# A graph layer with attention and mixture-of-experts on one core: element loads, a clear, five copies and the link computation change engine or place

## The chip, the cores and the metric

One core of a Trainium2 chip runs the whole kernel in one launch. The metric is the device time of that launch in microseconds (us). The engines are TensorE (PE in the profile, with its weight loads as PEld), VectorE (DVE), ScalarE (ACT), GpSimd (POOL) and SyncE (SP, which here only issues DMAs). SPq in a row means the queue of SP.

## What is computed

The reference takes 3125 nodes with 256 features, 50000 directed edges sorted by target, and the weights of a graph attention layer and of a mixture of six experts:

```
xn = layernorm(x)
Q, K, V = xn@Wq+bq, xn@Wk+bk, xn@Wv+bv        # 8 heads of 32
s = sum(Q*K, per head) / sqrt(32)
alpha = leaky_relu(s[src] + s[dst])           # edges and a loop per node
attn = softmax of alpha over each dst, times V[src], summed per dst
h = batch_norm(xn + attn@Wo+bo);  h = batch_norm(h + relu(h@W1+b1)@W2+b2)
x = x + h
x = x + top-2 of 6 experts (three dense layers each) of layernorm(x)
```

## The kernel before, in words

The program is a row of phases; each phase is one block, and the next block starts when all engines are through with the last one.

**Planning** (`plan_steps`, L263 to L466) is what the change touches most. Edges are cut into 391 tiles of 128, nodes into 25 windows of 128. A step is one pair of an edge tile and a node window; there are 26 batches of 16 steps, 416 in all. Planning finds each step's tile and window, then picks each step's edges out by matrix products with one-hot columns.

- SP waits for VectorE's fills of the index tiles (`pads`), then issues six loads of `src` and `dst` (L331 to L333), then eight loads that fetch one element of each tile into `prevI` and `nextI` (L340, L343; four each, 96 to 98 elements of 4 bytes), then `x` in one transfer of 3072 rows (L344) and its last 53 rows in another (L346), then six transfers of weights and biases (L348, L350). `idx_in` counts the first fourteen, `x_in` the two of `x`.
- GpSimd makes six iotas and the identity, and clears `home`, the sums of the edge steps, 128 partitions by 7072 floats (L362).
- VectorE fills constants (L380 to L397), waits for all of `idx_in`, converts the indices (L399 to L402), computes for each tile when it starts (L409), waits for TensorE's count (L411), makes the one-hot columns `sel` (L413) and signals TensorE (L415). Then it waits for `x_in` and takes mean and variance of 25 node windows (L423, L426, L428).
- TensorE makes four products of eight matmuls each (L465), in the order: targets `dst`, the 96 columns around each tile, targets shifted by one, sources `src`. `selected` counts them.
- VectorE copies the first product into `dst` (L430) and makes `negRel` (L431); copies three parts of the second (`prev`, `first`, `final`, L434 to L436); from them it makes the tables `link`, `linked`, `through` and `throughBack` (L438 to L447, rows of 416 on 8 partitions); compares the third product with `dst` into `isLast` (L450); copies the fourth into `srcI` (L452); last it takes the reciprocal of ScalarE's square root (L370, L454). All of this stands in VectorE's own program order.

**Projection** (`project_nodes`, L123) follows: 25 windows, each normalized by ScalarE (L177), transposed and multiplied by TensorE (L242, L251), biased by VectorE (L229) and stored into a table in DRAM (L154). Its first instructions are VectorE's L218 and L219.

**Edge steps** (`run_steps`, L484) follow. GpSimd issues 416 indirect gathers from that table, one per step (L600), up to three batches ahead of their use; from the fourth batch on it waits for `home_done`. The head of the block has, for seven groups of four batches, ScalarE spread the targets, TensorE transpose them, VectorE compare neighbours (L740) and scale the result into `edge` (L742). At the end of this loop VectorE waits for ScalarE's `edge_ready` and raises `start`, which lets SP issue one load of V rows (L607). Then batch 0 is prepared: ScalarE makes one-hot tiles (L644, L647), copies the gathered scores (L655) and the transposed ones (L659); VectorE's next instruction is the first scan (L762), which waits for L659. Each later batch waits at L655 for all sixteen of its gathers.

**The rest** (merging, two feed-forward products with batch norms, routing, experts) is not touched.

## Time and profile before

| | us |
|---|---|
| median of 3 runs | 1114.01 (1113.73 to 1114.73) |
| time of the profiled execution | 1117.18 |
| span in its profile | 1115.5 |

| engine | busy us | share of the span |
|---|---|---|
| TensorE | 826.7 | 74% |
| VectorE | 696.6 | 62% |
| ScalarE | 507.4 | 45% |
| GpSimd | 559.2 | 50% |

Planning runs from 0 to 40.2 us, the projection from there to about 119, the edge steps from there to about 660, the rest to the end. A row of a timeline gives start, duration, engine, line, operation and tiles, a count where like instructions follow each other, and in brackets how long the engine had been idle and what ended that. Busy time says nothing of who waits for whom; the waits and the timeline do.

### The profile page before, as it was taken

To read this page: it belongs to the slowest core of one execution; us is meant where nothing else is said; L and a number is where in the kernel's file an instruction comes from. 1 tells how busy PE (TensorE), PEld (TensorE's weight loads), DVE (VectorE), ACT (ScalarE), POOL (GpSimd) and SP (SyncE) were. 2 spreads that over 40 slices of the span, in tenths; PEclk is the share of its full clock that TensorE was granted. 3 is DMA by queue.
4 is the path that set the end of the run, shared out by engine and by line. 5 is a ranking of instruction groups with operands and counts; after the bars stand their busy time and mean duration, and the time that the engine had idled before them with its cause. 6 is when DMAs were issued, how large, how long until landed. Compare 5 with 4: busy or idle time off the path is not lost. (4 is left out here: it accounts for less than half of the span.)

```text
span 1115.5 us, 14868 instructions
## 1 busy us (share of the span) xinstructions
PE 826.7 (74%) x3686; PEld 533.6 (48%) x3686; DVE 696.6 (62%) x1797; ACT 507.4 (45%) x1260; POOL 559.2 (50%) x591
## 2 busy tenths in 40 slices
PE   4599448678777777877767774889968269999950
PEld 2366234344444454544434442434455158888840
DVE  7666438778788787887877878832265822222226
ACT  0233566566575665666656621121136324444410
POOL 2011577777777777777777703100000047777720
PEclk9799659988899888898998986989969579999985
DMA  5011664444344344434333300090002012333348
GB/s 172 10 48 48 155 206 111 108 109 108 108 109 110 109 108 108 110 109 109 108 108 109 108 14 1 0 313 1 0 20 99 1 54 94 93 95 95 92 126 264
DMA packets 66872, 107.35 MB, mean 96 GB/s; under 512 B 16473, under 2 KB 49262, under 8 KB 66798
## 3 DMA queue, kind: packets, MB, share of 16 engines
q0 software_dynamic: 25728, 71.99, 23.2%
q1 hardware_dynamic: 41070, 34.50, 9.8%
q8 instruction: 31, 0.51, 0.2%
q14 instruction: 43, 0.35, 0.1%
HBM read 88.73 MB, written 17.72 MB: 95 GB/s over the span
## 5 line engine op out<-in xcount | busy, mean ns | idle before, releaser
L600 POOL DMA_INDIRECT steps_rows<-node_table,plan_step_srcI x416 | 396.5, 953 | 135.5 <-issue 124.6
L970 PE MATMUL steps_psHome<-steps_rows,steps_hotHome 128*128 128x272 f32 x832 | 309.0, 485 | 62.8 <-DVE edges_home L756 31.2
L756 DVE TENSOR_TENSOR edges_home<-edges_home,steps_psHome 128x272 f32 x416 | 179.9, 432 | 95.1 <-PE steps_psHome L970 69.8
L970 PEld LDWEIGHTS steps_psHome<-steps_rows,steps_hotHome 128*128 128x128 f32 x832 | 154.5, 219 | 147.7 <-DVE edges_home L756 80.5
L644 ACT ACTIVATE steps_away<-plan_iota,plan_negRel 128x128 bf16<-128x128 f32 x416 | 132.0, 390 | 0.0
L835 DVE TENSOR_TENSOR steps_rows<-steps_rows,steps_psExp 128x1024 f32<-128x1024 f32 x104 | 126.2, 1214 | 0.3 <-ACT steps_psExp L671 0.3
L1759 POOL DMA_INDIRECT experts_xg<-x_rows,dense_gatherI x60 | 68.1, 1136 | 94.6 <-POOLq L1938 76.7
L679 ACT CAST steps_hotHome<-steps_hot 128x512 f32<-128x512 bf16 x104 | 64.2, 617 | 65.0 <-PE steps_psHome L970 65.0
L1766 POOL DMA_INDIRECT expert_rows<-experts_zo,dense_scatterI x60 | 59.6, 993 | 35.7 <-DVE experts_zo L1820 25.7
L251 PE MATMUL project_psQKV<-nodes_wqkv,project_xnT_ring 128*128 128x512 f32 (+1 forms) x200 | 71.2, 501 | 0.0
L1820 DVE TENSOR_TENSOR experts_zo<-experts_psE,dense_eb 128x256 f32<-128x256 f32 x60 | 25.5, 424 | 66.5 <-PE experts_psE L1876 66.5
L647 ACT ACTIVATE steps_hot<-steps_away 128x512 bf16<-128x512 bf16 x104 | 65.5, 630 | 3.3
L665 ACT COPY steps_hotT<-steps_psHot 128x512 bf16<-128x512 bf16 x104 | 55.7, 586 | 21.9 <-PE steps_psHot L927 21.9
L1812 DVE COPY experts_wbuf<-dense_ew 128x1028 f32 x30 | 20.8, 697 | 67.7 <-ACT experts_h L1793 67.0
L1793 ACT ACTIVATE experts_h<-experts_psB,experts_wbuf 128x256 f32<-128x256 f32 x60 | 28.5, 474 | 70.6 <-PE experts_psB L1865 70.6
L1865 PE MATMUL experts_psA<-experts_xgT,experts_wbuf 128*128 128x256 f32 x240 | 58.6, 388 | 0.8 <-ACT experts_xgT L1784 0.8
L1876 PE MATMUL experts_psE<-dense_ew,experts_h 128*128 x240 | 57.0, 381 | 0.7 <-ACT experts_h L1793 0.7
L1865 PE MATMUL experts_psB<-experts_h,experts_wbuf 128*128 128x256 f32 x240 | 56.9, 380 | 0.0
L920 PE MATMUL steps_psJoin<-all_ident,steps_ss 128*128 128x128 f32 x26 | 9.7, 372 | 63.4 <-ACT steps_ss L655 63.4
L165 POOL COPY all_xnT<-project_xnT_ring 128x256 f32 (+1 forms) x25 | 10.3, 413 | 91.9 <-ACT project_xnT_ring L185 91.9
L1251 PE MATMUL ffn_psF<-all_xnT,all_w 128*128 (+2 forms) x112 | 47.2, 576 | 5.5 <-DVE all_xnT L1279 5.5
L1239 ACT ACTIVATE ffn_hidden<-ffn_psF,all_b 128x512 f32<-128x512 f32 (+1 forms) x28 | 17.7, 633 | 71.9 <-PE ffn_psF L1251 71.5
(307 smaller groups left out, 1296.3 us busy)
## 6 DMA issues: line engine op xcount, KB each, us to landing
steps_rows<-node_table,plan_step_srcI POOLq DMA_INDIRECT x416, 2.8
experts_z<-expert_rows SPq DMA_DIRECT2D x12, 512.0 KB, 8.7
node_table<-project_qkv SPq DMA_DIRECT2D x25, 132.0 KB, 1.7
edges_x_rows<-node_table SPq DMA_DIRECT2D x1, 3200.0 KB
edges_x_rows<-in_x_dram SPq DMA_DIRECT2D x1, 3072.0 KB
dense_xN<-in_x_dram SPq DMA_DIRECT2D x1, 3072.0 KB
dense_ew<-in_L_ffn_expert_w_dram SPq DMA_DIRECT2D x4, 768.0 KB
x_rows<-route_x SPq DMA_DIRECT2D x6, 512.0 KB, 2.9
```

The source lines that it names most:

```text
L251: last = nc.tensor.matmul(psQKV[k][:, lo:hi], xnT_ring[:, k, c * P:(c + 1) * P], wqkv[:, c, lo:hi], start=(c == 0), stop=(c == DC - 1))
L600: pool.indirect_dma_start(rows[b % RING][:, s, 0:ROW], None, io["table"], bass.IndirectOffsetOnAxis(plan["srcI"][:, b * SB + s:b * SB + s ...
L644: last = nc.scalar.activation(away[:, g % 2, s, :], plan["iota"][:], ACT.Abs, bias=plan["negRel"][:, bass.ds(x * SB + g * G + s, 1)])
L647: nc.scalar.activation(hot16[:, k, g, :, :], away[:, g % 2, :, :], ACT.Relu, bias=1.0, scale=-1.0).then_inc(hot_ready, 1)
L679: nc.scalar.copy(hotHome[:, g % 2, :, :], hot16[:, k, g, :, :]).then_inc(home_hot_ready, 1)
L756: nc.vector.tensor_tensor(h, h, psHome[(k * SB + s) % BANKS][:, 0:HOME], ALU.add).then_inc(home_added, 1)
L835: nc.vector.tensor_tensor(v, v, ex, ALU.mult).then_inc(msg_ready, 1)
L970: nc.tensor.matmul(psHome[(k * SB + s) % BANKS][:, 0:HOME], hotHome[:, s // G % 2, s % G, :], rows[k][:, s, :], start=True, stop=True).the ...
L1759: pool.indirect_dma_start(xg[:, i % GRING, b, :], None, io["x2"], bass.IndirectOffsetOnAxis(gatherI[:, col:col + 1], 0)).then_inc(gathered ...
L1766: pool.indirect_dma_start(io["mixed"], bass.IndirectOffsetOnAxis(scatterI[:, col:col + 1], 0), zo[:, i % 2, b, :], None).then_inc(zo_out[i ...
L1865: last = nc.tensor.matmul(ps[o][:, 0:S], wbuf[:, i % 2, lo:lo + P], src[:, i % 2, c, :], start=(c == 0), stop=(c == DC - 1))
L1876: last = nc.tensor.matmul(psE[b][:, 0:D], h2[:, i % 2, c, b * P:(b + 1) * P], ew3[:, bass.ds(e, 1), c, :].rearrange("p a n -> p (a n)"), s ...
```

## The change

- The eight element loads go from SP's queue to ScalarE's; each queue issues its own.
- On SP, `x` comes right behind the six index loads, its last 53 rows first, as 48 and 5 rows; `x_in` now counts three transfers.
- GpSimd no longer clears `home`; it fills one zero column (its first instruction), and ScalarE copies that column, broadcast, over the 7072 columns of `home`, behind its element loads.
- TensorE's order becomes `dst`, `src`, around, shifted.
- ScalarE copies the products of `dst`, around (three parts) and shifted out of PSUM; VectorE copies only `srcI`.
- The link tables and the comparison of `isLast` are computed by VectorE at the end of the loop in the head of the edge steps, behind L742 and before `start`. They use four fewer tiles, with `prev`, `first`, `final` and `opens` kept in `plan`.

```
@@ plan_steps, SP @@
-        ends = ...; starts = ...
-            for c in range(TCH):
-                sp.dma_start(prevI[...], ends[lo - 1:hi - 1, :]).then_inc(idx_in, 16)
-            for c in range(TCH):
-                sp.dma_start(nextI[...], starts[lo:hi, :]).then_inc(idx_in, 16)
+        sp.wait_ge(x_pad, 1)
+        for lo, hi in ((0, NTAIL // 16 * 16), (NTAIL // 16 * 16, NTAIL)):
+            sp.dma_start(xN[lo:hi, NT - 1, :], io["x"][(NT - 1) * P + lo:(NT - 1) * P + hi, :]).then_inc(x_in, 16)
         sp.dma_start(xN[:, 0:NT - 1, :], ...).then_inc(x_in, 16)
-        sp.wait_ge(x_pad, 1)
-        sp.dma_start(xN[0:NTAIL, NT - 1, :], io["x"][(NT - 1) * P:N, :]).then_inc(x_in, 16)
@@ GpSimd @@
+        nc.gpsimd.memset(zero[:], 0.0).then_inc(zero_ready, 1)
         ...
-        nc.gpsimd.memset(home[:], 0.0)
@@ ScalarE @@
+        act.wait_ge(pads, 4)
+        ends = ...; starts = ...
+            ...
+        act.wait_ge(zero_ready, 1)
+        nc.scalar.copy(flat, bcast(zero[:, 0:1], [P, (NT + 1) * HOME]))
+        act.wait_ge(selected, 1)
+        nc.scalar.copy(dst[:], psSel[0][:, 0:STEPS]).then_inc(dst_kept, 1)
         act.wait_ge(var_ready, 1)
         nc.scalar.activation(xstd[:], xvar[:], ACT.Sqrt).then_inc(std_ready, 1)
+        act.wait_ge(selected, 3)
+        for n, name in enumerate(("prev", "first", "final")):
+            nc.scalar.copy(plan[name][:], psSel[2][n * 32:n * 32 + HEADS, 0:STEPS])
+        act.wait_ge(selected, 4)
+        nc.scalar.copy(plan["isLast"][:], psSel[3][:, 0:STEPS])
@@ VectorE @@
-        dve.wait_ge(x_in, 32)
+        dve.wait_ge(x_in, 48)
         ...
         nc.vector.tensor_scalar(xvar[:], ...).then_inc(var_ready, 1)
-        ...
+        dve.wait_ge(selected, 2)
+        c.mark(nc.vector.tensor_copy(plan["srcI"][:], psSel[1][:, 0:STEPS]))
+        dve.wait_ge(dst_kept, 1)
         c.mark(nc.vector.tensor_tensor(plan["negRel"][:], wp128[:], dst[:], ALU.subtract))
         dve.wait_ge(std_ready, 1)
         nc.vector.reciprocal(rstd[:], xstd[:])
@@ TensorE @@
-        ... ((dstF[:, :, 0:P], P), (around[:], 96), (dstF[:, :, 1:P + 1], P), (srcF[:], P))
+        ... ((dstF[:, :, 0:P], P), (srcF[:], P), (around[:], 96), (dstF[:, :, 1:P + 1], P))
@@ run_steps, VectorE, behind the loop over groups @@
+        c.mark(nc.vector.tensor_tensor(prev[:], first[:], prev[:], ALU.is_equal))
+        c.mark(nc.vector.tensor_tensor(final[:], first[:], final[:], ALU.is_equal))
+        c.mark(nc.vector.tensor_tensor(plan["isLast"][:], dst[:], plan["isLast"][:], ALU.not_equal))
+        c.join()
+        c.link(nc.vector.tensor_tensor(link[:], prev[:], plan["opens"][:], ALU.mult))
+        c.mark(nc.vector.tensor_tensor(prev[:], final[:], link[:], ALU.mult))
+        c.mark(nc.vector.tensor_tensor(first[:, 0:STEPS - 1], final[:, 0:STEPS - 1], link[:, 1:STEPS], ALU.mult))
+        c.mark(nc.vector.memset(first[:, STEPS - 1:STEPS], 0.0))
+        c.mark(nc.vector.tensor_scalar(plan["linked"][:, 0:STEPS], link[:], -1.0, BIG, ALU.add, ALU.mult))
+        c.join()
+        c.mark(nc.vector.tensor_scalar(plan["through"][:], prev[:], -1.0, BIG, ALU.add, ALU.mult))
+        c.mark(nc.vector.tensor_scalar(plan["throughBack"][:, :, ::-1], first[:].rearrange("h (b s) -> h b s", s=SB), -1.0, BIG, ALU.add, ALU.mult))
         dve.wait_ge(edge_ready, len(groups))
         c.join()
         apart(dve, start)
```

## Rows read from the trace of the kernel before

**Rows 1.** Gathers of the edge steps, the view of line 600

```profile
L600 POOL DMA_INDIRECT steps_rows<-node_table,plan_step_srcI x416: 942/947/1288, 120.1 to 642.2; - x139
```

**Rows 2.** Waits by total, edge steps: who for whom: us, times, longest

```profile
POOL steps_rows L600 <- issue: 124.6, 380, 9.1
ACT steps_ss L655 <- DMA steps_rows<-node_table,plan_step_srcI: 79.0, 25, 4.0
...
POOL steps_rows L600 <- PE steps_psHome L970: 11.0, 36, 0.3
```

**Rows 3.** Timeline, first 15 us: start, us, engine line op tiles, count, idle

```profile
0.82 1.28 ACT L370 ACT_TABLE_LOAD   x1 [0.82 <-PEq L1957]
...
2.18 5.98 POOL L362 MEMSET edges_home<- 128x7072 f32 x1
...
3.10 5.09 DVE L388 TENSOR_SCALAR planning_stepOfI<-planning_stepOfI 128x16 int32<-128x16 int32 x1
...
4.43 0.27 SPq L333 DMA_DIRECT2D planning_dstI<-in_dst_dram  x1
4.75 1.48 SPq L340 DMA_DIRECT2D planning_prevI<-in_dst_dram  x4
6.27 1.83 SPq L343 DMA_DIRECT2D planning_nextI<-in_dst_dram  x4
...
8.13 0.43 SPq L344 DMA_DIRECT2D edges_x_rows<-in_x_dram  x1
...
8.61 4.66 SPq L346 DMA_DIRECT2D edges_x_rows<-in_x_dram  x1
...
13.31 2.08 SPq L348 DMA_DIRECT2D nodes_wqkv<-in_L_gnn_Wq_dram  x1
```

**Rows 4.** Timeline, 9 to 41 us, the planning's chain

```profile
9.43 0.43 DVE L399 CAST planning_srcF<-planning_srcI 98x512 f32<-98x512 int32 x1 [0.18 <-DMA planning_nextI<-in_dst_dram]
...
16.74 5.06 PE L465 MATMUL planning_psSel<-planning_sel,planning_dstF 98*128 98x416 f32 x8 [2.82 <-DVE planning_window_of_step L415]
...
17.51 0.36 DVE L419 TENSOR_SCALAR planning_window_start<-planning_window_of_step 128x416 f32<-128x416 f32 x1
...
21.93 8.27 DVE L423 BATCH_NORM_STATS2 planning_x_stats<-edges_x_rows 128x6 f32<-128x256 f32 x25 [4.05 <-DMA edges_x_rows<-in_x_dram]
...
27.23 2.96 PE L465 MATMUL planning_psSel<-planning_sel,planning_srcF 98*128 98x416 f32 x8
...
32.02 0.18 DVE L428 TENSOR_SCALAR planning_x_var<-nodes_meanvar 128x25 f32<-128x25 f32 x1
...
32.23 0.23 ACT L370 ACTIVATE planning_x_std<-planning_x_var 128x25 f32<-128x25 f32 x1 [30.13 <-DVE planning_x_var L428]
...
35.07 0.58 DVE L438 TENSOR_TENSOR planning_t<-planning_first_of_step,planning_prev_of_step 8x416 f32<-8x416 f32 x1
...
38.88 0.59 DVE L450 TENSOR_TENSOR plan_isLast<-plan_dst_of_step,planning_psSel 128x416 f32<-128x416 f32 x1
...
39.89 0.30 DVE L454 RECIPROCAL nodes_rstd<-planning_x_std 128x25 f32<-128x25 f32 x1
40.50 0.19 DVE L218 TENSOR_TENSOR project_offset<-nodes_meanvar,nodes_rstd 128x25 f32<-128x25 f32 x1 [0.31 <-PEq L1922]
```

**Rows 5.** Windows: from:to length, engines' busy us, granted clock, DMA share, GB/s

```profile
9.65:19.00 9.35, 3.83 (x8) 1.63 (x9) 6.38 (x21) 0.00 (x0) 0.00 (x0) 1.00 1.05 343
34.00:34.50 0.50, 0.00 (x0) 0.00 (x0) 0.47 (x2) 0.00 (x0) 0.00 (x0) 0.96 0.00 0
40.50:48.10 7.60, 6.51 (x13) 3.41 (x14) 0.37 (x3) 2.72 (x6) 0.80 (x2) 0.50 0.00 0
```

**Rows 6.** DMA issues, first 26 us: size, us from issue to landing

```profile
nodes_wqkv<-in_L_gnn_Wq_dram SPq DMA_DIRECT2D x1, 256.0 KB, 7.4
```

**Rows 7.** Timeline, 41 to 49 us, TensorE

```profile
41.59 1.18 PE L242 MATMUL project_psT<-all_ident,project_xn 128*128 128x128 f32 x4 [11.41 <-ACT project_xn L177]
...
42.74 5.49 PE L251 MATMUL project_psQKV<-nodes_wqkv,project_xnT_ring 128*128 128x512 f32 x8
...
48.29 2.75 PE L251 MATMUL project_psQKV<-nodes_wqkv,project_xnT_ring 128*128 128x512 f32 x8
```

**Rows 8.** ScalarE's copies out of PSUM by shape: count, busy us, mean ns

```profile
L628 ACT COPY edges_x_rows<-steps_psHome 128x512 f32<-128x512 f32 x6 | 3.4, 571 | 2.1 <-PE steps_psHome L1010 2.1
...
L628 ACT COPY edges_x_rows<-steps_psHome 128x256 f32<-128x256 f32 x1 | 0.4, 353 | 0.0
```

**Rows 9.** Timeline, head of the edge steps, four engines

```profile
124.09 1.05 POOL L600 DMA_INDIRECT steps_rows<-node_table,plan_step_srcI  x1 [0.30 <-issue]
...
134.59 0.29 DVE L742 TENSOR_SCALAR plan_edge<-edges_x_rows 128x254 bf16<-128x254 f32 x1
...
135.11 0.38 SPq L607 DMA_DIRECT2D edges_x_rows<-node_table  x1
...
145.64 0.30 ACT L655 COPY steps_ss<-steps_rows 128x128 f32<-128x128 f32 x1
...
147.23 0.42 DVE L762 TENSOR_TENSOR_SCAN steps_fwd<-plan_edge,steps_ssT 128x128 f32<-128x128 bf16 x1 [12.35 <-ACT steps_ssT L659]
```

More of the change, by code:

```diff
@@ L293, in plan_steps @@
     dst = plan["dst"]
-    prev = a.sb("prev_of_step", [HEADS, STEPS])
-    first = a.sb("first_of_step", [HEADS, STEPS])
-    final = a.sb("final_of_step", [HEADS, STEPS])
-    whole = a.sb("whole", [HEADS, STEPS])
-    opens = a.sb("opens_tile", [HEADS, STEPS])
-    t1 = a.sb("t1", [HEADS, STEPS])
-    t2 = a.sb("t2", [HEADS, STEPS])
+    opens = plan["opens"]
+    zero = a.sb("zero", [P, 1])
     iotaI = a.sb("iotaI", [P, P], I32)
@@ L321, in plan_steps @@
     selected = a.sem("selected")
+    dst_kept = a.sem("dst_kept")
+    zero_ready = a.sem("zero_ready")
     block = a.ctx.enter_context(nc.Block())
@@ L333, in _ @@
             sp.dma_start(t[LASTP:LASTP + 1, TCH - 1, 0:ETAIL], io[name][full + LASTP * P:E].rearrange("(t e) -> t e", t=1)).then_inc(idx_in, 16)
-        ends = io["dst"][0:(ET - 1) * P].rearrange("(t e) -> t e", e=P)[:, P - 1:P]
-        starts = io["dst"][ETAIL:E].rearrange("(t e) -> t e", e=P)[:, P - ETAIL:P - ETAIL + 1]
-        with nc.allow_non_contiguous_dma(reason="one element of each tile"):
-            for c in range(TCH):
-                lo, hi = max(1, c * TC), min(ET, (c + 1) * TC)
-                sp.dma_start(prevI[lo - c * TC:hi - c * TC, c:c + 1], ends[lo - 1:hi - 1, :]).then_inc(idx_in, 16)
-            for c in range(TCH):
-                lo, hi = c * TC, min(ET - 1, (c + 1) * TC)
-                sp.dma_start(nextI[0:hi - lo, c:c + 1], starts[lo:hi, :]).then_inc(idx_in, 16)
+        sp.wait_ge(x_pad, 1)
+        for lo, hi in ((0, NTAIL // 16 * 16), (NTAIL // 16 * 16, NTAIL)):
+            sp.dma_start(xN[lo:hi, NT - 1, :], io["x"][(NT - 1) * P + lo:(NT - 1) * P + hi, :]).then_inc(x_in, 16)
         sp.dma_start(xN[:, 0:NT - 1, :], io["x"][0:(NT - 1) * P, :].rearrange("(j p) d -> p j d", p=P)).then_inc(x_in, 16)
-        sp.wait_ge(x_pad, 1)
-        sp.dma_start(xN[0:NTAIL, NT - 1, :], io["x"][(NT - 1) * P:N, :]).then_inc(x_in, 16)
         for n, w in enumerate(("Wq", "Wk", "Wv")):
@@ L368, in _ @@
     def _(act):
+        act.wait_ge(pads, 4)
+        ends = io["dst"][0:(ET - 1) * P].rearrange("(t e) -> t e", e=P)[:, P - 1:P]
+        starts = io["dst"][ETAIL:E].rearrange("(t e) -> t e", e=P)[:, P - ETAIL:P - ETAIL + 1]
+        with nc.allow_non_contiguous_dma(reason="one element of each tile"):
+            for c in range(TCH):
+                lo, hi = max(1, c * TC), min(ET, (c + 1) * TC)
+                act.dma_start(prevI[lo - c * TC:hi - c * TC, c:c + 1], ends[lo - 1:hi - 1, :]).then_inc(idx_in, 16)
+            for c in range(TCH):
+                lo, hi = c * TC, min(ET - 1, (c + 1) * TC)
+                act.dma_start(nextI[0:hi - lo, c:c + 1], starts[lo:hi, :]).then_inc(idx_in, 16)
+        flat = home[:].rearrange("p a d -> p (a d)")
+        act.wait_ge(zero_ready, 1)
+        nc.scalar.copy(flat, bcast(zero[:, 0:1], [P, (NT + 1) * HOME]))
+        act.wait_ge(selected, 1)
+        nc.scalar.copy(dst[:], psSel[0][:, 0:STEPS]).then_inc(dst_kept, 1)
         act.wait_ge(var_ready, 1)
         nc.scalar.activation(xstd[:], xvar[:], ACT.Sqrt).then_inc(std_ready, 1)
+        act.wait_ge(selected, 3)
[3 more added lines that the diff above has]
+        nc.scalar.copy(plan["isLast"][:], psSel[3][:, 0:STEPS])
     @block.vector
@@ L462, in _ @@
         pe.wait_ge(sel_ready, 1)
-        for n, (rows, width) in enumerate(((dstF[:, :, 0:P], P), (around[:], 96), (dstF[:, :, 1:P + 1], P), (srcF[:], P))):
+        for n, (rows, width) in enumerate(((dstF[:, :, 0:P], P), (srcF[:], P), (around[:], 96), (dstF[:, :, 1:P + 1], P))):
             for k in range(TCH):
@@ L742, in _ @@
             c.mark(nc.vector.tensor_scalar(plan["edge"][:, members[0]:members[-1] + 1, 1:P], differs[:, k, 0:n, 0:P - 1], -BIG, None, ALU.mult))
+        prev, first, final, link = (plan[n] for n in ("prev", "first", "final", "link"))
+        c.mark(nc.vector.tensor_tensor(prev[:], first[:], prev[:], ALU.is_equal))
[10 more added lines that the diff above has]
+        c.mark(nc.vector.tensor_scalar(plan["throughBack"][:, :, ::-1], first[:].rearrange("h (b s) -> h b s", s=SB), -1.0, BIG, ALU.add, ALU.mult))
         dve.wait_ge(edge_ready, len(groups))
```

24 lines of the change are left out of this document (2 added, 22 removed).

## The prediction, made before the changed kernel ran

> **What bounds the kernel now.** I read the waits of the edge steps first, since they hold half of the span. The 416 gathers start from 120.1 to 642.2 us [rows 1], 1.26 us apart, of which 0.95 is the instruction. GpSimd waited for TensorE only 11.0 us in all, while ScalarE waited 79.0 us for gathers, once in each of 25 batches [rows 2]. So the edge steps last as long as GpSimd's 416 gathers, and nothing that starts them earlier is lost behind them; a few us more on VectorE in one batch are not seen either.
>
> Then the timeline of the first 41 us, which is a serial prologue: whatever it loses moves every gather. The reader is to see three chains in it. The **index chain**: VectorE may convert the indices at 9.43, when the last element load is in; TensorE's products start at 16.74 and the fourth ends at 27.23 + 2.96 = 30.19 [rows 4]. The **x chain**: statistics start at 21.93, after 4.05 us in which VectorE waited for x, and the variance comes at 32.02 [rows 4]. The **tail**: from 32.02 to the reciprocal's end at 40.19, VectorE alone works, and the projection starts at 40.50 [rows 4]. GpSimd's clear of 5.98 us holds VectorE's three small instructions, begun at 3.10, until 8.19 [rows 3]; the wait for the element loads ends only a little later, so both have to go if either is to give time.
>
> **The change, part by part.** The sum is made against the profiled execution (1117.18 us, 3.2 above the median of 1114.01); the gain is taken off the median.
>
> *Index chain.* SP issues its six index loads until 4.70; the eight element loads take SP 1.48 + 1.83 = 3.31 us more, until 8.10, and the data are used 1.33 us later [rows 3, 4]. ScalarE can start at the same 2.4 as SP. At SP's price it is done at 5.7, which gives 7.0 for L399. If the two queues only take turns, ScalarE's eighth is behind 15 others, 2.4 + 16 × 0.41 = 9.0, and L399 starts at 10.3. I take 7.5, near the lower end, because the issuing times are the issuing engine's own rows. With the clear gone VectorE's constants (six short conversions, 1 to 2 us) end well before. So this chain moves by 1.9: VectorE is free for statistics at 15.9 and the fourth product ends at 28.3.
>
> *Start of x.* The large transfer was issued at 8.13 [rows 3]. Now it stands behind six loads (4.70) and two tail pieces at about 0.45 each: 5.6, and 6.0 with the same slowing as above; 2.1 us earlier. Bounds: 5.6, and 9.0 if the queues take turns.
>
> *The 53 rows.* From 9.65 to 19.00 the queues moved 343 GB/s, that is 3207 KB, and all of x is 3200 KB; yet statistics start at 21.93 [rows 4, 5]. Wq stands behind the 53 rows in the same queue, and was in at 13.31 + 7.4 = 20.7 [rows 3, 6]. So something small of x came late, after even Wq. Without it I put x at 19.4, some 0.4 after its last byte could pass: a gain of 2.5, between 0 and 2.9. The Trainium skill, "DMA: Bandwidth & Descriptors", section "Why a DMA increments its semaphore by 16 and not by 1", says that a transfer is spread over the largest number of engines up to 16 that divides its slowest dimension, so 53 rows would all go to one engine, 48 to sixteen and 5 to five; by it the estimate is 54 KB at a sixteenth of 343 GB/s, 2.5 us. With the middle of the bounds, 1.5, the total would be 1.0 us higher.
>
> With both, x is in at 19.4 − 2.1 = 17.3, after VectorE is free (15.9). Statistics to variance take 10.09 [rows 4]: 27.4.
>
> *The tail.* VectorE now has srcI, negRel and the reciprocal: some 1.5 us, 28.9. ScalarE has its root, done 0.44 after the variance started [rows 4], and then four copies out of PSUM of 416 columns. Rows 8 give 353 ns for 256 columns and 571 for 512, so 0.49 each, about 0.45 back to back: 27.4 + 0.44 + 1.85 = 29.7. The last product is at 28.3, its copy could not end before 28.8. So ScalarE ends the block, 0.8 us behind VectorE, and with the handover of 0.31 [rows 4] the projection starts at 30.0 instead of 40.5: **10.5 us**.
>
> *The clear on ScalarE.* At (571 − 353)/256 = 0.85 ns per column [rows 8], 7072 columns take 6.0 us, from about 6 to 12; a table load of its own (1.28 [rows 3]) would make it 13. It is covered until the first product is copied, not before 19; at twice the price it would still be. Without that cover it would cost its 6 us.
>
> *TensorE's clock.* The granted clock fell in the half microsecond from 34.0, 4 us after the fourth product's end at 30.19, and stood at 0.50 (1.2 of 2.4 GHz) from 40.5 to 48.1 [rows 4, 5]. The first window's eight matmuls took 5.49 us there, the second's 2.75 [rows 7]. Now TensorE rests from 28.3 to its first transpose, which comes 1.09 after L218 [rows 4, 7]: 31.1, or 2.8 us. That is shorter than the rest after which it fell, so I take 2.4 GHz to stay: **2.7 us**, bounds 0 and 2.9.
>
> *The head of the edge steps.* The moved work was 3.81 us from L438 to L450 and one comparison more, 0.58 [rows 4]: 4.4 us. VectorE ended its loop at 134.88 and then sat 12.35 us until 147.23 [rows 9]; it costs nothing, with 8 us to spare. Uncovered it would cost 4.4, once. SP's load of V rows (L607, 135.11) starts that much later; only the merge needs it. Three of the moved instructions are of the kind that the gather beside L742 may have met: that gather took 1.05 against a median of 0.947 [rows 1, 9]. I take 0.2 for the three, between 0 and 0.5. Against the change speaks the Trainium skill, "SBUF — State Buffer", section "SBUF: two separate sides": a fast-mode VectorE instruction locks GpSimd out of the shared port while it writes descriptors. By that rule the three would cost up to their own time, an estimated 1.1 us, and the total would be 0.9 higher.
>
> Sum: 10.5 + 2.7 − 0.2 = 13.0 us; 1114.0 − 13.0 = **1101.0**.
>
> **The rivals.**
> - *The clock falls all the same* (the rest of 2.8 us is enough). For it: only falls after some 4 us are in rows 4 and 5, so 3 is untested. 10.3 us, 1103.7. 14%.
> - *The two queues take turns.* L399 at 10.3, the fourth product at 31.1; x issued at 9.0, in at 20.3, variance at 30.4, projection at 33.0. Gain 7.5 + 2.7 − 0.2: 1104.0. Against it: nothing shows that one issue of 0.4 us is the queues' common resource. 12%.
> - *The late piece of x was not the 53 rows.* x in at 19.8, projection at 32.5, TensorE's rest 5.3 us, and the clock falls: 8.0 − 0.2, 1106.2. 7%.
> - *ScalarE's last issues stall behind x,* as SP's did for 4.66 us at 8.61 [rows 3]: L399 at about 14.5, the fourth product at 35.3, projection at 36.1: 4.4 + 2.7 − 0.2, 1107.1. 5%.
> - *Slower: the element loads are served last.* ScalarE's loads of 4 bytes now run beside 4.4 MB on SP's queue, where they used to run before it. If the engines gave them their turn only when x, weights and biases are through, they would land some 14 us later than now, L399 at 23.8, the fourth product at 44.6, the projection at 45.4: 4.9 later, less 2.7, plus 0.2: 1116.4. The change begins to lose when L399 starts after 21.4. Against it: four of the eight should be issued before x. 3%.
> - *The clear's move frees nothing,* because VectorE's three instructions were held by something else than the clear: L399 stays at 9.43, statistics start at 17.9, the fourth product is at 30.2, projection at 31.0: 9.5 + 2.7 − 0.2, 1102.0. 4%.
>
> **How the numbers follow.** The forecast has 55%. Its own range: with 7.0 for L399 and 5.6 for x, and ScalarE's copies no slower than VectorE's three, 1.7 us less, 1099.3; with the middle of the late piece's bounds and the full port lock 1102.9. The range over the cases is 1099.0 to 1105.5; it leaves out the three slowest rivals (15%) and little at the low end. About 0.2% (2.2 us) is what a measurement of this kernel can tell from no change. All cases but one are faster by over that; the slow one is at its edge. Faster 0.95, same 0.02, slower 0.03.
>
> **What would show it.** Right: no long VectorE instruction before 8 us, L399's counterpart near 7.5, statistics from near 17.3, ScalarE's copy of the shifted product as the last work of planning, L218 near 30.0, granted clock 1.00 from 30 to 34, the first window's matmuls in 2.8 us, an idle VectorE of about 8 us before the first scan, and the last gather 522 us after the first. Wrong: SP issues of x after 7 us, a statistics start later than 18, a clear on ScalarE that ends after the first product, or gathers further than 1.26 us apart.

## The result: half of the forecast gain, and the profile after

| | before | changed |
|---|---|---|
| median, us | 1114.73 (5 runs) | 1108.95 (5 runs, 1106.26 to 1111.80) |
| profiled execution, us | 1117.18 | 1106.26 |
| span in its profile, us | 1115.5 | 1104.5 |

The ratio is 0.9943, with an interval from 0.9921 to 0.9965; a second measurement of the same pair gave 0.9937 (0.9924 to 0.9951). So the change is faster by 6.4 to 7.0 us by these ratios, where 13.0 were forecast, and 1108.95 lies outside the range (1099.0 to 1105.5). The changed kernel's profile is that of the fastest of its five runs.

The timeline of the changed kernel, first 40 us. Columns: start, duration (us), engine, line, operation, tiles, count; in brackets the idle time before and what ended it.

```profile
2.88 0.31 DVE L396 TENSOR_SCALAR planning_stepOfI<-planning_stepOfI 128x16 int32<-128x16 int32 x1
...
4.07 2.25 ACTq L367 DMA_DIRECT2D planning_nextI<-in_dst_dram  x4
...
5.48 0.40 SPq L335 DMA_DIRECT2D edges_x_rows<-in_x_dram  x1
...
7.64 6.08 ACT L370 COPY edges_home<-planning_zero 128x7072 f32<-128x7072 f32 x1
10.84 0.43 DVE L407 CAST planning_srcF<-planning_srcI 98x512 f32<-98x512 int32 x1 [6.41 <-DMA planning_nextI<-in_dst_dram]
...
19.21 8.25 DVE L431 BATCH_NORM_STATS2 planning_x_stats<-edges_x_rows 128x6 f32<-128x256 f32 x25
...
29.18 2.96 PE L453 MATMUL planning_psSel<-planning_sel,planning_dstF 98*128 98x416 f32 x8
...
29.29 0.18 DVE L436 TENSOR_SCALAR planning_x_var<-nodes_meanvar 128x25 f32<-128x25 f32 x1
...
32.18 0.51 ACT L379 COPY plan_isLast<-planning_psSel 128x416 f32<-128x416 f32 x1 [1.05 <-PE planning_psSel L453]
32.98 0.19 DVE L218 TENSOR_TENSOR project_offset<-nodes_meanvar,nodes_rstd 128x25 f32<-128x25 f32 x1 [2.30 <-PEq L1925]
...
34.97 2.85 PE L251 MATMUL project_psQKV<-nodes_wqkv,project_xnT_ring 128*128 128x512 f32 x8
...
37.87 2.75 PE L251 MATMUL project_psQKV<-nodes_wqkv,project_xnT_ring 128*128 128x512 f32 x8
```

Read against [rows 3, 4, 7]: VectorE's small instruction at L396 takes 0.31 us and not 5.09, the large transfer is issued at 5.48 instead of 8.13, and ScalarE needs 3.94 us for its eight issues where SP had needed 3.35. But the line that decides is L407: the indices are converted at **10.84**, later than before (9.43) and not at 7.5. The last element load had been issued at 6.32, so it took 4.5 us, against 1.33 before. Everything in the index chain follows: the fourth product ends at 32.14 (forecast 28.3; 3.3 us of this come from L407, and 0.5 from the four products, which took 14.0 us instead of 13.45), ScalarE's copy of it at 32.69, and L218 starts at 32.98 (forecast 30.0). The x chain was not what the end waited for: the variance stood at 29.29. Even that was late by the indices: the statistics start at 19.21 without idle time before them, because VectorE came to them only then.

In the head of the edge steps, GpSimd's gathers and VectorE's first scan in the changed kernel:

```profile
125.24 1.53 POOL L588 DMA_INDIRECT steps_rows<-node_table,plan_step_srcI  x1 [0.30 <-issue]
125.37 0.57 DVE L734 TENSOR_TENSOR plan_isLast<-plan_dst_of_step,plan_isLast 128x416 f32<-128x416 f32 x1
125.98 0.58 DVE L736 TENSOR_TENSOR plan_link<-plan_prev_of_step,plan_opens_tile 8x416 f32<-8x416 f32 x1
...
127.08 0.95 POOL L588 DMA_INDIRECT steps_rows<-node_table,plan_step_srcI  x1 [0.30 <-issue]
127.63 0.58 DVE L740 TENSOR_SCALAR plan_linked<-plan_link 8x416 f32<-8x416 f32 x1
...
128.33 1.11 POOL L588 DMA_INDIRECT steps_rows<-node_table,plan_step_srcI  x1 [0.30 <-issue]
...
137.14 0.42 DVE L763 TENSOR_TENSOR_SCAN steps_fwd<-plan_edge,steps_ssT 128x128 f32<-128x128 bf16 x1 [8.24 <-ACT steps_ssT L647]
```

VectorE still idles 8.24 us before its first scan [rows 9 had 12.35], as forecast. The gathers at 125.24 and 128.33 ran beside the moved instructions and took 0.58 and 0.16 us longer than usual; the one between them, at 127.08, did too and lost nothing. The view of the gathers' line, all 416 of them, minimum, median and maximum in ns, then first and last start:

```profile
L588 POOL DMA_INDIRECT steps_rows<-node_table,plan_step_srcI x416: 942/947/1528, 109.7 to 633.0; - x139
```

The first gather is 10.4 us earlier than in [rows 1], the last 9.2, the end of the span 11.0.

### The profile page after: what moved, and what is told of

Same layout as the page of the kernel before. It is cut to its first block and busy times, and to the rows that moved or that the text cites. A ratio compares the mean times of both kernels' runs of the same rounds, so it can differ in the third digit from the quotient of the medians.

```text
span 1104.5 us, 14872 instructions
## 1 busy us (share of the span) xinstructions
PE 827.0 (75%) x3686; PEld 535.0 (48%) x3686; DVE 689.7 (62%) x1793; ACT 517.4 (47%) x1267; POOL 554.3 (50%) x591
## 5 line engine op out<-in xcount | busy, mean ns | idle before, releaser
L971 PE MATMUL steps_psHome<-steps_rows,steps_hotHome 128*128 128x272 f32 x832 | 314.8, 495 | 60.0 <-issue 29.2
L971 PEld LDWEIGHTS steps_psHome<-steps_rows,steps_hotHome 128*128 128x128 f32 x832 | 159.0, 224 | 144.7 <-DVE edges_home L757 76.8
L251 PE MATMUL project_psQKV<-nodes_wqkv,project_xnT_ring 128*128 128x512 f32 (+1 forms) x200 | 68.6, 486 | 0.0
L165 POOL COPY all_xnT<-project_xnT_ring 128x256 f32 (+1 forms) x25 | 10.3, 414 | 87.8 <-ACT project_xnT_ring L185 87.8
L1866 PEld LDWEIGHTS experts_psA<-experts_xgT,experts_wbuf 128*128 128x128 f32 x240 | 46.6, 195 | 7.7 <-issue 1.1
```

The source lines that it names most:

```text
L251: last = nc.tensor.matmul(psQKV[k][:, lo:hi], xnT_ring[:, k, c * P:(c + 1) * P], wqkv[:, c, lo:hi], start=(c == 0), stop=(c == DC - 1))
L971: nc.tensor.matmul(psHome[(k * SB + s) % BANKS][:, 0:HOME], hotHome[:, s // G % 2, s % G, :], rows[k][:, s, :], start=True, stop=True).the ...
L1866: last = nc.tensor.matmul(ps[o][:, 0:S], wbuf[:, i % 2, lo:lo + P], src[:, i % 2, c, :], start=(c == 0), stop=(c == DC - 1))
```

## The experiments

All kernels below are the changed kernel with one edit, unless said otherwise. "Conversion" is the start of VectorE's first index conversion, L407 above. Ratios are against the kernel before, run in turn on the same chip; the batches ran on different chips, so that differences of medians between them are good to about 1 us.

### Both kernels measured again

> The changed kernel, unchanged, a second look. In its first profile VectorE converted the indices at 10.84 us, 4.5 us after ScalarE had issued the last element load, and not at 7.5 as predicted; the five times lay from 1106.3 to 1111.8. Theory A (the element loads share the engines with x, packet by packet, and those of 97 rows with one engine suffer most): the conversion starts again between 10 and 12 us, and differs a little from run to run. Theory B (a single disturbed profile): it starts at 7 to 8 us and the projection near 30. The median tells whether 1109 is the kernel's time: A says 1107 to 1110, B 1101 to 1103.

> The kernel before, a second look, to know how much its stretches vary: first gather 119 to 121, first to last gather 521 to 525 us, last gather to the end 472 to 474, if only the edge steps wander, as they do in four looks at the changed kernels (521.8 to 524.9). If the edge steps of the kernel before stay at 522.0 within 0.3, the 1 to 3 us more of the others belong to the change.

The changed kernel again: 1108.75 us, conversion at 11.01, L218 at 34.05. So 10.84 was no accident, and the time is 1109. The kernel before again: 1115.35 us, conversion at 9.54, L218 at 40.44, first gather at 120.07, 521.6 us from first to last gather.

The second profile of the changed kernel shows a loss that the first had not. Windows of the changed kernel's second profile (from:to, length, busy us of PE, PEld, DVE, ACT, POOL, granted clock, DMA share, GB/s), then its timeline:

```profile
35.00:36.00 1.00, 0.80 (x4) 0.49 (x4) 0.00 (x0) 0.97 (x4) 0.00 (x0) 0.77 0.00 0
36.00:37.00 1.00, 1.00 (x3) 0.50 (x2) 0.00 (x0) 1.00 (x3) 0.48 (x2) 0.50 0.00 0
```

```profile
35.14 1.18 PE L242 MATMUL project_psT<-all_ident,project_xn 128*128 128x128 f32 x4 [1.93 <-ACT project_xn L177]
...
36.12 4.20 PE L251 MATMUL project_psQKV<-nodes_wqkv,project_xnT_ring 128*128 128x512 f32 x8
...
40.38 2.75 PE L251 MATMUL project_psQKV<-nodes_wqkv,project_xnT_ring 128*128 128x512 f32 x8
```

The granted clock falls to 0.50 (1.2 GHz) between 35 and 36 us, although TensorE had rested only from 33.22 to 35.14, and the first window takes 4.20 us instead of 2.85. Its four products had also taken longer, 14.9 us from first start to last end against 14.0.

### Is it x, and is it the loads of 97 rows?

```diff
 # x_waits: SP, before the tail pieces of x
+        sp.wait_ge(idx_in, 224)
 # split97: ScalarE, loads of 97 rows become 96 and 1; VectorE waits for 256
+                for lo, hi in (((lo, hi),) if hi - lo == TC else ((lo, lo + 96), (lo + 96, hi))):
```

> SP waits for all fourteen index loads before it issues any of x; all else as in the changed kernel. Theory A and rival C (contention with x in either form): the conversion starts at 7.4 to 8.2 us, since nothing shares the engines; x is issued near 8.3, statistics start near 20, the variance near 30.1, and the projection starts near 32.7: about as the changed kernel, within 1 us. Rival D (ScalarE's queue is slow by itself): the conversion stays at 10.8, x is in near 23.5, the projection starts near 36 and the total rises by 3 us or more.

> The two element loads of 97 rows are made as 96 rows and 1 row, all else as in the changed kernel; two DMA issues more on ScalarE. Theory A (97 rows go to one DMA engine, whose turns are shared with x): the indices are converted at 7.7 to 8.5 us instead of 10.84, the fourth product ends near 29.5, the projection starts near 30.4 instead of 33.0, the total falls by 2 to 3 us against the changed kernel. Rival C (every element load waits its turn behind x, however it is spread): conversion at 10.8 to 11.5, no gain. Rival D (ScalarE's queue is just slower to issue, so two issues more make it later): 11.5 or later.

The kernel in which x waits, timeline:

```profile
4.07 2.12 ACTq L368 DMA_DIRECT2D planning_nextI<-in_dst_dram  x4
...
7.95 0.43 DVE L408 CAST planning_srcF<-planning_srcI 98x512 f32<-98x512 int32 x1 [3.52 <-DMA planning_nextI<-in_dst_dram]
...
8.66 0.40 SPq L336 DMA_DIRECT2D edges_x_rows<-in_x_dram  x1
...
20.85 8.27 DVE L432 BATCH_NORM_STATS2 planning_x_stats<-edges_x_rows 128x6 f32<-128x256 f32 x25 [4.46 <-DMA edges_x_rows<-in_x_dram]
...
33.60 0.19 DVE L218 TENSOR_TENSOR project_offset<-nodes_meanvar,nodes_rstd 128x25 f32<-128x25 f32 x1 [1.25 <-PEq L1926]
```

The eight loads are issued as before, until 6.19, and are in at 7.95: 1.8 us. It is **SP's bulk traffic beside them**, x and the weights behind it, that costs the 3 us. The total is 1110.36, 0.9942: what the index chain wins, x loses, as every theory with contention had it; L218 was expected near 32.7 and came at 33.60, and TensorE, which rested 6 us here, ran its first window in 4.73 us.

Theory A fell. With the 97 rows split the conversion came at 13.36, 2.5 us later, and the total was 1111.44 (0.9956). The split also pushed the loads of `nextI` back, so this run alone leaves a doubt; a later one, with half of `nextI` held, does not: there both loads of 97 rows went out by 4.04 as in the changed kernel, only loads of 98 and 96 elements were late, and the conversion came at 12.64. I then formed theory E, a price per load.

The DMA view tells when the element loads themselves moved. In the changed kernel, in the windows 7 to 8 and 8 to 9 us, queue, kind: packets, MB, share of 16 engines (q10 appears only in kernels in which ScalarE issues loads, q1 is SP's):

```profile
q1 hardware_dynamic: 277, 0.28, 90.3%
...
q1 hardware_dynamic: 291, 0.30, 98.8%
q10 hardware_dynamic: 59, 0.00, 3.3%
```

The same view for each microsecond, packets of q10:

| kernel | 2 to 7 us | 7 to 8 | 8 to 9 | 9 to 10 | 10 to 11 | 11 to 12 | 12 to 13 | conversion |
|---|---|---|---|---|---|---|---|---|
| x waits | 849 | 19 | 0 | 0 | 0 | 0 | 0 | 7.95 |
| five loads | 826 | 0 | 0 | 0 | 0 | 0 | 0 | 7.90 |
| changed | 756 | 0 | 59 | 45 | 8 | 0 | 0 | 10.84 |
| 97 rows split | 676 | 0 | 4 | 100 | 69 | 37 | 14 | 13.36 |
| half of nextI held | 644 | 0 | 0 | 95 | 74 | 53 | 2 | 12.64 |
| nextI held, two loads | 420 | 0 | 0 | 64 | 256 | 95 | 5 | 12.80 |
| nextI held, four loads | 420 | 0 | 0 | 91 | 87 | 157 | 113 | 13.44 |

(The last three kernels and the one with five loads are described below.) In the changed kernel 756 of 868 packets had moved before 7 us. The last 112 stood still while SP's queue moved 277 packets, and then took until past 10 us. They are one load's: behind the pause there are 224 in the two kernels in which two loads went out late, and 448 with four. So the last load was caught, and late is its data, not only the signal that it had landed.

### Fewer loads

```diff
-            ...
+            act.dma_start(prevI[1:TC, 0:1], ends[0:TC - 1, :]).then_inc(idx_in, 16)
+            act.dma_start(prevI[:, 1:TCH - 1], ends[TC - 1:(TCH - 1) * TC - 1, :].rearrange("(c t) o -> t (c o)", t=TC)).then_inc(idx_in, 16)
+            act.dma_start(prevI[0:ET - (TCH - 1) * TC, TCH - 1:TCH], ends[(TCH - 1) * TC - 1:ET - 1, :]).then_inc(idx_in, 16)
+            act.dma_start(nextI[:, 0:TCH - 1], starts[0:(TCH - 1) * TC, :].rearrange("(c t) o -> t (c o)", t=TC)).then_inc(idx_in, 16)
+            act.dma_start(nextI[0:ET - 1 - (TCH - 1) * TC, TCH - 1:TCH], starts[(TCH - 1) * TC:ET - 1, :]).then_inc(idx_in, 16)
```

> The same 782 single elements in five loads instead of eight (columns 1 and 2 of the previous elements in one, columns 0 to 2 of the next in one); all else as in the changed kernel. Theory E (each element load costs some 1.2 us of waiting beside x, by its count and not by its elements: two loads more, of 96 and 1 rows, moved the conversion from 10.84 to 13.36): ScalarE has issued all five near 4.9, before x moves, and the conversion starts at 7 to 8.5 us; the fourth product ends 2.3 to 3.5 earlier than 32.1 to 33.2, the projection starts at 30 to 31 and the total falls by 2 to 3 us. Rival C (each element waits behind x): the conversion stays at 10 to 11.5, no change within 1 us.

The five-load kernel, timeline:

```profile
4.89 0.45 ACTq L366 DMA_DIRECT2D planning_nextI<-in_dst_dram  x1
...
5.46 0.40 SPq L335 DMA_DIRECT2D edges_x_rows<-in_x_dram  x1
...
7.90 0.43 DVE L406 CAST planning_srcF<-planning_srcI 98x512 f32<-98x512 int32 x1 [3.47 <-DMA planning_nextI<-in_dst_dram]
...
17.23 8.27 DVE L430 BATCH_NORM_STATS2 planning_x_stats<-edges_x_rows 128x6 f32<-128x256 f32 x25 [0.88 <-DMA edges_x_rows<-in_x_dram]
...
26.23 2.96 PE L452 MATMUL planning_psSel<-planning_sel,planning_dstF 98*128 98x416 f32 x8
...
27.33 0.18 DVE L435 TENSOR_SCALAR planning_x_var<-nodes_meanvar 128x25 f32<-128x25 f32 x1
...
30.02 0.19 DVE L218 TENSOR_TENSOR project_offset<-nodes_meanvar,nodes_rstd 128x25 f32<-128x25 f32 x1 [1.30 <-PEq L1924]
...
32.01 2.85 PE L251 MATMUL project_psQKV<-nodes_wqkv,project_xnT_ring 128*128 128x512 f32 x8
...
34.91 2.75 PE L251 MATMUL project_psQKV<-nodes_wqkv,project_xnT_ring 128*128 128x512 f32 x8
```

The median is **1103.47 us**, ratio 0.9899 (0.9884 to 0.9915): 12.0 us below the kernel before and some 4 to 5 below the changed one (5.3 by the medians, 4.2 and 4.9 by the ratios). But for the conversion, 0.4 us later than the forecast's 7.5, its rows are the forecast's: x in at 17.23 (17.3), the variance at 27.33 (27.4), L218 at 30.02 (30.0), the clock kept. The first gather is at 106.77, 13.4 us earlier than before.

### Which law?

First all element loads were held until SP had issued the large transfer of x, in eight and in five pieces.

```diff
 # late8, late5
+        sp.sem_inc(x_go, 1)         # SP, behind the large transfer of x
+        act.wait_ge(x_go, 1)        # ScalarE, before its first load
```

> The changed kernel's eight element loads, but ScalarE waits until SP has issued the large transfer of x (near 5.9 us) before it issues the first: all eight run beside x, 782 elements. Their issues should take 3.9 us or more, until about 9.9. Theory E (each load costs a wait of some 1.2 us beside x, in the order of the queue): first at about 7.5, the eighth 7 to 9 us later: the conversion starts at 15 to 17 us. Rival C (the wait is by elements, 782 of them, of which some 400 still ran beside x in the changed kernel for 3 us of delay): 14 to 16, and then the kernel with five loads has the same. Rival F (beside x a load only lands late once, and the loads overlap): issue end plus 1.3 to 3 us, 11 to 13.

> The same 782 elements in five loads, again held until SP has issued the large transfer of x. Theory E: three loads fewer are 3 to 4 us: the conversion starts at 11.5 to 13.5 us, well before that of the eight. Rival C (by elements): within 0.7 us of the kernel with eight held loads. Against the kernel with five loads that are not held (7.90) it tells how much of that kernel's gain is being through before x and how much is the number.

The conversion in each, eight loads first:

```profile
9.26 6.76 ACTq L370 DMA_DIRECT2D planning_nextI<-in_dst_dram  x4
...
22.24 0.43 DVE L410 CAST planning_srcF<-planning_srcI 98x512 f32<-98x512 int32 x1 [17.81 <-DMA planning_nextI<-in_dst_dram]
```

```profile
9.27 5.37 ACTq L368 DMA_DIRECT2D planning_nextI<-in_dst_dram  x1
...
14.67 1.30 ACTq L369 DMA_DIRECT2D planning_nextI<-in_dst_dram  x1
...
21.81 0.43 DVE L409 CAST planning_srcF<-planning_srcI 98x512 f32<-98x512 int32 x1 [17.37 <-DMA planning_nextI<-in_dst_dram]
```

Both are far later than any theory said, and three loads fewer gave 0.4 us: theory E does not hold. Part of it is that the issue itself stalled: one load occupied ScalarE's queue for 5.37 us, as L346 had done on SP's [rows 3]. And these loads were served mostly when the bulk was through: by the DMA view ScalarE's queue moved 17 to 19 packets in each microsecond from 14 to 18 us, and 505 of its 868 (476 of 826 with five loads) only from 18 us on, when x, the weights and the biases ran out (346 to 347 GB/s from 15 to 16 us, 197 to 203 from 19 to 20, almost none from 21 on). The kernels took 1117.0 and 1117.2 us, one execution each, where the kernel before took 1115.6 (nine executions, up to 1116.4): the slow rival of the prediction exists, if the loads are late enough, and near the 21.4 us that it gave for the conversion.

Then the number of loads and of elements were taken apart.

```diff
 # rows1x2: two loads of one element behind the eight; VectorE waits for 256
+        for n in range(2):
+            act.dma_start(spareI[0:1, n:n + 1], starts[n:n + 1, :]).then_inc(idx_in, 16)
 # held4: act.wait_ge(x_go, 1) before the four loads of nextI
 # held2: the same, with nextI in the two merged loads of the five-load kernel
 # held_half: act.wait_ge(x_go, 1) before the third load of nextI
```

> Two more loads on ScalarE's queue, of one element each, behind the eight of the changed kernel. By number of loads (1.2 us each, from the split of the 97 rows): the conversion starts at 13.0 to 13.8 us. By elements of each engine (some 0.33 us each beside x, from 13 elements in the changed kernel and 20 in the one with the 97 rows split): 0.3 to 1.5 later than the changed kernel's 10.84 and 11.01, because the lowest engine gets two elements more.

> The four loads of nextI (98, 98, 98, 96 elements, 27 to each of the engines that share in all) are held until the large transfer of x is issued; the four of prevI are not. By elements: 6.9 + 27 x 0.33 = 15.8, between 15 and 17.5. By number of loads: 6.9 + 4 x 1.2 = 11.7, up to 13. If they are served only when x is through: 19 or later.

> The same elements of nextI held, in two loads (294 and 96) instead of four. By elements: as the kernel with four, within 0.7 us. By number of loads: 2.4 us earlier than with four.

> Only the last two loads of nextI (98 and 96 elements, 13 to each engine) are held until x is issued. By elements: 6.9 + 13 x 0.33 = 11.2, between 10.5 and 12.5, some 4.5 us earlier than with all four held. By number of loads: 6.9 + 2.4 = 9.3 to 10. Served only when x is through: 19 or later.

All profiles in which the conversion waited for the element loads (it did not in the five-load kernel with GpSimd's clear, below), in the order of the last element load's issue. The four kernels of the last fence were executed once each (1107.25, 1108.57, 1111.68 and 1109.15 us in the order of their edits, the kernel before 1115.88), so their conversions have no spread of their own:

| kernel | last issue ends, us | conversion, us | between |
|---|---|---|---|
| five loads | 5.34 | 7.90 | 2.6 |
| clear on GpSimd | 6.12 | 10.17 | 4.1 |
| x waits | 6.19 | 7.95 | 1.8 |
| x waits, 53 rows last | 6.19 | 7.68 | 1.5 |
| links in planning | 6.21 | 11.00 | 4.8 |
| changed, second profile | 6.23 | 11.01 | 4.8 |
| changed | 6.32 | 10.84 | 4.5 |
| 97 rows split | 6.73 | 13.36 | 6.6 |
| half of nextI held | 6.78 | 12.64 | 5.9 |
| nextI held, two loads | 6.83 | 12.80 | 6.0 |
| two more loads of one element | 6.84 | 11.08 | 4.2 |
| five loads, on SP | 7.05 | 8.28 | 1.2 |
| nextI held, four loads | 7.90 | 13.44 | 5.5 |
| kernel before, second profile | 8.09 | 9.54 | 1.5 |
| kernel before | 8.10 | 9.43 | 1.3 |
| five loads, all held | 15.97 | 21.81 | 5.8 |
| eight loads, all held | 16.02 | 22.24 | 6.2 |

Two more loads of one element did not delay the conversion by 2.5 us but by 0.1 to 0.2: not the number. Four loads and two loads with the same elements: 13.44 and 12.80, not 2.4 apart; with half of the elements 12.64, not 11.2: not the elements either, at the 0.33 us that I had put on each. What the tables show is nearer to the rival F that the two held kernels were tried against, though at twice its price or more (1.3 to 3 us): where the last loads were issued from about 6 us on, on ScalarE's queue with x on SP's, the conversion came **4 to 6.6 us after the last issue instead of 1.2 to 1.8**, and several late loads overlap. The kernels with all loads held, where x was nearly through and the issue stalled, are a case of their own. With x beside them and the last issue between 6.12 and 6.32, one load or little more is caught and the conversion is at 10.2 to 11.0; between 6.73 and 7.90, the two loads of one element left aside, two to four are, and it is at 12.6 to 13.4. What decides how long the queue stands still, and why the kernel with the 97 rows split is later than the one with half of `nextI` held, is open.

### The other parts, one by one

The clear given back to GpSimd, in the changed and in the five-load kernel:

```diff
+        nc.gpsimd.memset(home[:], 0.0)
-        nc.scalar.copy(flat, bcast(zero[:, 0:1], [P, (NT + 1) * HOME]))
```

> GpSimd clears the sums again, where it did before the change, and ScalarE does not; all else as in the changed kernel. VectorE's small instructions should be held from 3.1 until about 8.2 again. Theory A or C: the indices are not there before 10.8 anyway, so the projection starts at 33.0 as in the changed kernel, and the total is the same within 0.5 us: the clear's move gave nothing here. Rival: the element loads' landing or ScalarE's issues are tied to the clear (ScalarE's table load and copy), then the conversion moves by more than 0.5 us.

> The five-load kernel with the sums cleared by GpSimd again. Now the element loads are in at 7.9, and the clear should decide: VectorE's small instructions are held from 2.9 to 8.2 and the constants end near 9.2, so the conversion starts near 9.2 instead of 7.9, the fourth product ends near 30.5 instead of 29.2, the projection starts near 31.3 instead of 30.0: 1.3 us slower than the five-load kernel (1103.5), 1104.8. Rival: the clear holds nothing that matters, 1103.5.

Timeline of the five-load kernel with the clear on GpSimd:

```profile
2.87 5.34 DVE L393 TENSOR_SCALAR planning_stepOfI<-planning_stepOfI 128x16 int32<-128x16 int32 x1
...
9.19 0.42 DVE L404 CAST planning_srcF<-planning_srcI 98x512 f32<-98x512 int32 x1
...
31.14 0.19 DVE L218 TENSOR_TENSOR project_offset<-nodes_meanvar,nodes_rstd 128x25 f32<-128x25 f32 x1 [2.01 <-PEq L1922]
```

In the changed kernel: 1109.65 us (0.9944), 0.7 to 0.9 above the kernel without, inside both spreads. Its conversion came 0.7 to 0.8 us earlier, more than the 0.5 that the rival named, while the last issue ended 0.1 to 0.2 earlier; whether that is the clear or the spread of these landings is open. In the five-load kernel the clear holds VectorE again (5.34 us), the conversion has no idle time in front of it, and L218 is 1.1 us later; the medians, 1104.14 and 1103.47, differ by less than their spread.

```diff
 # links_back: the moved link code stands behind the reciprocal in planning again
+        dve.wait_ge(sel_kept, 4)
```

> The link tables and the comparison are made in planning again, by VectorE behind the reciprocal and ScalarE's copies; all else as in the changed kernel. Planning should end 4.0 to 4.8 us later than in the changed kernel (its ScalarE copies end it there), so the total rises by 4 us if the head of the edge steps hides them. If instead they cost GpSimd's gathers what the first profile shows (one gather of 1.53 and one of 1.11 us where 0.95 is usual), the stretch from first to last gather is 0.7 to 0.8 us shorter than in the changed kernel and the total rises by 3.3. TensorE rests about 5 us more before the projection, so its clock may fall, worth up to 2.7 more. A rival says that the move costs 1.5 to 3 us in the edge steps: then the total rises by 3 or less.

1114.29 us (0.9985, 0.9976 to 0.9994): 5.5 slower than the changed kernel. From the fourth product's end (32.95) to L218 (38.35) it took 5.40 us, against 0.84 and 0.83 in the two profiles of the changed kernel: 4.6 us; and the first window took 5.15 us. So the head of the edge steps does hide these instructions. In this kernel the gathers spread over 523.6 us, with the moved work out of the head; the changed kernel's two profiles have 523.3 and 521.8, the kernel before 522.0 and 521.6, and the kernels with x waiting and with GpSimd's clear 524.8 each. None of the gathers of the head took over 1.14 us here, where each profile of a kernel with the moved work there has one of 1.51 to 1.53: the 0.7 us of the two slow gathers belong to the moved instructions. But the total of the stretch wanders by more than that, with the median gather between 946 and 949 ns. A rival to plain wandering is left: of the kernel before's two profiles the longer has 522.0, and fifteen of the sixteen profiles of the other kernels have more, up to 525.1, 1.6 us more on average. So one or two microseconds may be a price of the change itself; no run here takes that apart.

```diff
 # x_waits_tail: x waits, and its last 53 rows are one piece behind the rest
+        sp.dma_start(xN[0:NTAIL, NT - 1, :], io["x"][(NT - 1) * P:N, :]).then_inc(x_in, 16)
```

> As the kernel in which x waits for the index loads (there statistics started at 20.85, 12.2 us after the issue of the large transfer at 8.66, with VectorE free since 16.4), but with the last 53 rows in one piece behind the large transfer, as before the change. If these 53 rows were what held x back (the prediction's 2.5 us), statistics start 2.5 us later counted from the issue of the large transfer, 14.7; if the late piece was another, 12.2 again. The kernel before had 13.8.

```profile
7.67 0.40 SPq L334 DMA_DIRECT2D edges_x_rows<-in_x_dram  x1
...
21.36 8.26 DVE L431 BATCH_NORM_STATS2 planning_x_stats<-edges_x_rows 128x6 f32<-128x256 f32 x25 [5.23 <-DMA edges_x_rows<-in_x_dram]
```

From the issue of the large transfer to the statistics: 13.7 us here, 13.8 in the kernel before, 12.2 with the two pieces ahead and x waiting, 11.8 in the five-load kernel. The 53 rows were a late piece, by 1.5 to 1.9 us and not 2.5; the median was 1109.80.

```diff
 # sp_merged5: the five merged loads are issued by SP, between the indices and x
```

> The five merged element loads on SP, behind the index loads and ahead of x, instead of on ScalarE; all else as in the five-load kernel. SP issues them from 4.75 to about 7.3, x then at about 8.1 instead of 5.5; the loads land near 8.5 and the conversion starts near 8.6; x is in near 19.8, the variance near 29.9, the projection near 32.5, with TensorE's rest over 3 us and its clock perhaps lost: 2.5 us slower than the five-load kernel with the clock kept, up to 5 without. If the second queue gave nothing, it is as fast as the five-load kernel.

1108.23 us (0.9940): the large transfer is issued at 7.92, L218 comes at 32.85, and the first window takes 4.43 us. The second queue is worth 4.8 us with five loads (4.6 by the ratios), though SP's own five were in as early as 8.28: 2.8 us at L218, where x is issued 2.5 us later, and 1.6 us of clock in the first window.

## Why the prediction was wrong, point by point

- **What bounds the kernel** was right. GpSimd's gathers set the edge steps, and the head start of planning came through: first gather 10.4 us and end of the span 11.0 us earlier in the first profiles, 13.4 and 13.8 in the five-load kernel. What became of it behind the first gather is less sure (the sum below).
- **The index chain is the step that failed.** The prediction said that L399 would start at 7.5, "near the lower end, because the issuing times are the issuing engine's own rows". The issuing times were near enough (ScalarE's end at 6.32 where SP's price gave 5.7 and the 7.5 left room for 6.2, SP's large transfer at 5.48). What was carried over without ground was the 1.33 us from issue to use, which [rows 3, 4] show for loads that run with nothing beside them. Beside x it was 4.5 us, because the last load's packets stood still until past 8 us and ran until past 10. The term was −1.9 and measured +1.4: 3.3 us, and L218 at 32.98 instead of 30.0. The two rivals near this (queues taking turns, ScalarE's issues stalling) put the loss on the issue. That the first of them has 10.3 for the conversion and 33.0 for the projection, near the measured 10.84 and 32.98, is luck: x was issued at 5.48 and not at its 9.0. The second is priced too high besides: it takes the end of the stall at 13.27 from the kernel before, where x was issued 2.1 us later than the prediction's own 6.0. The slowest rival had the cause, the loads served behind x, but only in its extreme. The five-load kernel confirms the rest of the chain by taking this one step away.
- **Start of x**: 6.0 was said, 5.48 measured. **The 53 rows**: 2.5 taken, 1.5 to 1.9 measured: only with the odd piece behind the rest does the transfer need 13.7 us. The rule of the Trainium skill, "DMA: Bandwidth & Descriptors", section "Why a DMA increments its semaphore by 16 and not by 1", by which 53 rows go to one engine, agrees in kind; its estimate of 2.5 us was too high. That the two terms together gave 17.3, which the five-load kernel shows as 17.23, is luck in part: x started half a microsecond earlier than said and needed 11.8 us instead of 11.3.
- **The tail**: right to 0.1 us where the index chain does not end it: ScalarE's root and copies and the handover took 2.7 us from the variance to L218 in the five-load kernel, 2.6 forecast, and 2.65 in the kernel with x waiting. In the five-load kernel the fourth product ended at 29.19, just when its copy could start, so that there both chains end together.
- **The clear on ScalarE**: 6.08 us against 6.0, with its own table load, and covered. That GpSimd's clear held VectorE was right (0.31 us without it, 5.34 with it), but in the changed kernel it freed nothing, since the indices were not there.
- **The clock**: right in kind, too sure. In twelve profiles TensorE rested 1.9 us before the projection (2.8 was forecast); in ten the granted clock stayed and the first window took 2.85 us, in two, the second of the changed kernel and the one with the 97 rows split, the clock fell to 0.50 and it took 4.20 and 3.93. In these two the four products before the rest had taken 14.9 and 14.4 us, in the ten 13.6 to 14.1; whether that has to do with it was not tested. After the longer rests, 4.1 to 6.5 us, the first window took 4.43 to 5.25. The forecast gain of 2.7 shrank to 1.3 in the second profile. This may also be part of the wider spread of the changed kernel's times, which was not shown.
- **The head of the edge steps**: right, 8.24 us of idle time left. The gathers lost 0.74 us, not 0.2, and not where it was said: 0.16 beside the two last TENSOR_SCALAR instructions (L742, L743), nothing at 127.08 beside the third (L740), and 0.58 in the gather beside which only TENSOR_TENSOR instructions ran (L734 to L737), a kind that the forecast left out. The rule of the Trainium skill, "SBUF — State Buffer", section "SBUF: two separate sides", gave an estimated 1.1 us at most for the three TENSOR_SCALAR; that the measured sum is nearer to it does not confirm it, since most of the loss fell beside the others.

Added up against the profiles: 13.0 forecast, less 3.0 at L218, less 0.5 for the gathers, less 0 to 1.4 for the clock, leaves 8 to 9.5; the ratios show 6.4 to 7.0 and the two pairs of profiles 11.0 and 8.8. What lies behind the first gather differs too much to close the sum: the stretch of the gathers by up to 3.5 us (521.6 to 525.1, with the possible price of the change named above), and the part from the last gather to the end, which the change does not touch, between 470.9 and 473.8 us. It was not traced further.

## What to carry to other kernels

A landing time read where nothing else moves is not valid beside a bulk transfer: when a transfer is pulled forward, ask which small loads will be in flight with it, and price them by loads that ran beside such a transfer and not by 1.33. The only such row was Wq's 7.4 us [rows 6], which would have been too much (4.5 was measured) but a warning. Small loads that start a chain belong completely before the bulk. Holding the bulk back for them gave nothing (1110.36 us); fewer issues did: merging eight loads into five gained 4 to 5 us.

## What was not expected of the hardware

- Loads of 96 to 98 single elements that ScalarE issued from about 6 us on, with x running on SP's queue, were in 4.1 to 6.6 us after the last issue, with one to four of them late; with nothing beside them it was 1.2 to 1.8. In the changed kernel none of the late load's packets moved from 7 to 8 us, while SP's queue moved 277. The Trainium skill, "DMA: Bandwidth & Descriptors", section "Queues, rings and completion order", says that an engine's queues take turns, and that a completion increment lands only after every earlier write of that engine, across its queues. The first fits 8 to 9 us, when both queues moved packets (291 and 59), but does not by itself give the standstill before; the second is not what made these loads late, since their packets moved until past 10 us and the conversion followed at 10.84.
- A DMA issue on ScalarE's queue was held for 5.37 us (9.27 to 14.64), begun 3.8 us after SP had issued its large transfer, while SP's own next issue was held from 5.97 to 11.80.
- TensorE's granted clock fell after a rest of 1.9 us in two of twelve profiles.
